# A second single-row fetcher for layer one: ScalarE takes tile 1 of each group, SP's fetches wait for one tile only

## The chip, the core and the metric

The kernel runs on one core of a Trainium2 chip. The time is the device time of the whole program in microseconds; the kernel before takes 3446.54 us, the median of 3 runs (3445.03 to 3447.77). The engines of the core are TensorE (PE), VectorE (DVE), ScalarE (ACT), GpSimd (POOL) and SyncE (SP). Each works through its own program in order, and they wait for one another on semaphores. PE, DVE, ACT and POOL compute; SP, ACT and POOL also issue DMA transfers.

## The reference

Two graph attention layers over 12,500 nodes and 200,000 edges plus one self loop for each node, then a dense layer.

```python
def gat_conv(x, src, dst, W, att_src, att_dst, bias, heads):
    h = (x @ W).reshape(N, heads, Fout)
    a_s = jnp.einsum('nhc,hc->nh', h, att_src)
    a_d = jnp.einsum('nhc,hc->nh', h, att_dst)
    e = jax.nn.leaky_relu(a_s[src] + a_d[dst], NEG_SLOPE)
    m = jax.lax.stop_gradient(jax.ops.segment_max(e, dst, num_segments=N))
    ex = jnp.exp(e - m[dst])
    denom = jax.ops.segment_sum(ex, dst, num_segments=N)
    alpha = ex / (denom[dst] + 1e-16)
    msg = h[src] * alpha[:, :, None]
    out = jax.ops.segment_sum(msg, dst, num_segments=N)
    return out.reshape(N, heads * Fout) + bias
...
user_vec = user_emb[user_idx]
g = gat_conv(service_emb, src, dst, W1, att_src1, att_dst1, b1, heads=2)
g = jax.nn.elu(g)
g = gat_conv(g, src, dst, W2, att_src2, att_dst2, b2, heads=1)
ctx = g[context_idx].reshape(batch, -1)
return jnp.concatenate([user_vec, ctx], axis=1) @ fc_w + fc_b
```

## The kernel before

The kernel runs in stages. `weights_and_sort` sorts the edges by target node. `sum_messages` with the stage name "layer1" does the first layer, a second call with "layer2" the second, `finish_nodes` and `dense_layer` the rest. The change touches layer one only.

In layer one the sorted edges are cut into 26 groups of 64 tiles (`ROWS`), each of 128 edges. A tile needs one row of `table1` (69 floats, 276 bytes) for each of its 128 edges; the rows go to the 128 partitions of column `r` of the buffer `fetched`. The buffer holds two groups: even groups in columns 0 to 63, odd groups in columns 64 to 127. So the rows of group g take the places of those of group g-2. In the code `half` is 0 for an even group and 1 for an odd one, and `i` counts pairs of groups.

Who fetches:

- POOL fetches tiles 1 to 63 of each group, with one indirect DMA of 128 rows for each tile (L1379). Before the first it waits until group g-2 is summed (semaphore `summed`) and its row numbers are copied (`rows_copied`).
- SP fetches tile 0 of each group row by row. It loads 32 row numbers at a time into registers (L1407, four loads) and issues a DMA of one row for each (L1411, 128 of them). The row numbers come from a list in DRAM that an earlier stage wrote (`singles`, L597); SP fetches two groups' lists at a time (L1401). Before the first row of group g it waits, as POOL does, until group g-2 is summed.

What is done with a group:

- PE waits until all rows have landed, then turns the scores (L1435, four transposes).
- DVE and PE work out the running maxima (L1528 to L1593), ACT the exponentials (L1486, L1487) and two copies (L1489, L1491); PE turns the weights (L1449, L1451) and ACT copies them (L1495).
- For each of the 64 tiles DVE writes a weighted one-hot matrix (L1620), PE multiplies it with the fetched rows (L1456), and DVE adds the product to the accumulator `acc` (L1602). `summed` counts the products. It starts at 128, so that 128 + 64g + n means: groups before g are summed, and n tiles of group g.
- From group 3 (`LAG`) to the last, one chunk of 512 finished nodes is updated beside the tiles: PE at tiles 4 to 10, 18 to 24 and 40 to 43 (L1084, L1106), DVE ahead of fixed tiles (L1139 after tile 36's work), ACT in between: `parts` (L1145, L1146) when DVE has written its input (L1132), `copy_rows` (L1155, L1156) when PE has made the rows, then a store from ACT's queue (L1162). DVE's L1139 waits for L1146, so that what keeps ACT from L1145 can keep DVE from its tiles.

Semaphores, the loops' bodies and the order in them are written out by hand; nothing plans or reorders. `each_run` runs pair 0 and pair 1 unrolled, pairs 2 to 11 in a loop, and pair 12 unrolled (`last=True`).

Of the kernel before, what the change touches and what calls it, by code (L numbers as in the profile page):

```python
# [25 lines left out]
I32 = mybir.dt.int32  # L26
# [5 lines left out]
P = 128  # L32
# [525 lines left out]
def index_tiles(nc, dram, keep, m, scratch, ps_free, rows_now, rows_copied):  # L558
# [35 lines left out]
    def sync_marks(sp):  # L594
        sp.wait_ge(rows_ready, len(parts))
        for half in range(2):
            sp.dma_start(dram["singles"].rearrange("(b t) e -> t b e", t=2)[half:half + 1],  # L597
                         singles[half * ROWS:half * ROWS + 1, :, :]).then_inc(singles_out, 16)
        for half in range(2):
            for x in range(3):  # L600
                sp.dma_start(keep["marks"][:, x, half::2, :], marks[half * ROWS:(half + 1) * ROWS, x]
                             ).then_inc(marks_in, 16)
# [19 lines left out]
    def vector(dve):  # L622
        v = nc.vector
        mine = Steps(dve, step)
        for n, (lo, hi) in enumerate(parts):
# [17 lines left out]
            for half in range(2):  # L643
                of = slice(half * ROWS, half * ROWS + 1)
# [617 lines left out]
def sum_messages(nc, table, keep, marks, acc, heads, stage, rows, always, meanwhile=None, update=None, general=None,  # L1262
# [5 lines left out]
    with ExitStack() as stack:  # L1268
# [8 lines left out]
        own_loop = m.sbuf("own_loop", [rows, heads, P])  # L1277
# [10 lines left out]
        top = m.sbuf("top", [rows, heads, P])  # L1288
        dst_score = m.sbuf("dst_score", [rows, heads, P])
# [33 lines left out]
        alone = 1 if meanwhile else 0  # L1323
        if alone:
            single_rows = m.sbuf("single_rows", [1, 2, P], I32)
            list_in = m.sem("list_in")
# [43 lines left out]
        def _(pool):  # L1370
            if meanwhile:
                meanwhile["gpsimd"](pool)
            def two_groups(i, chunks, last=False):
                for half in range(2):
# [3 lines left out]
                    for r in range(half * rows + alone, (half + 1) * rows):  # L1378
# [13 lines left out]
        def _(sp):  # L1392
            if meanwhile:
                meanwhile["sync"](sp)
            if update:
# [3 lines left out]
                def two_groups(i):  # L1399
                    for half in range(2):  # L1400
                        sp.dma_start(single_rows[:, half, :], dram_singles[bass.ds(2 * i + half, 1), :]  # L1401
                                     ).then_inc(list_in, 16)
                    wait_alone(sp, list_in, 32 * i + 32, sp_passed)
                    for half in range(2):
                        wait_alone(sp, summed, (2 * i + half + 1) * rows, sp_passed)
# [15 lines left out]
        def _(pe):  # L1421
# [4 lines left out]
            def two_groups(i, chunks, last=False):  # L1426
                for half in range(2):
# [4 lines left out]
                    wait_alone(pe, landed[half], (i + 1) * (16 * (rows - alone)), pe_passed)  # L1432
# [40 lines left out]
        def _(act):  # L1473
# [7 lines left out]

            def two_groups(i, chunks, last=False, skipped=0):
                for half in range(2):
                    group = 2 * i + half
                    act.wait_ge(exponents_ready, group + 1)
# [9 lines left out]
                    nc.scalar.copy(weights_now[:, :, :], turned_weights).then_inc(weights_copied, 1)  # L1495
                    if chunks[half]:
                        update["loop"]["scalar"](act, group - LAG)

# [431 lines left out]
def declare(nc):  # L1930
# [9 lines left out]
    for name, shape, dt in (("keys", [1 + P * COLS], I32), ("singles", [GROUPS, P], I32), ("granules", [GRANULES, GRANULE], I32), ("rank_of", [P * P, 1], I32),  # L1940
# [91 lines left out]
```

## Time and profile before

| | us |
|---|---|
| median of 3 runs | 3446.54 |
| the profiled execution | 3446.13 |
| its span, from first to last instruction | 3444.3 |
| PE busy | 2001.0 (58%) |
| DVE busy | 2563.7 (74%) |
| ACT busy | 160.4 (5%) |
| POOL busy | 1866.8 (54%) |
| POOL, indirect fetches of both layers (L1379), 1766 | 1707.9 |
| ACT from the first exponentials of layer one to the last (L1486) | 593.03 to 2569.78 |

The page counts as busy only what an engine computes (and POOL's indirect DMAs). Instructions that issue a DMA from SP or ACT, register loads and branches are not in these shares: SP has none, though it issues 3328 single-row fetches, and ACT's 5% leave out what its queue does.

### The profile page before, as it was taken

The numbers are of one execution on the slowest core, as the hardware profiler recorded it, in microseconds if no ns is written. First come the engines' busy times: TensorE is split into PE (matmuls) and PEld (weight loads), VectorE is DVE, ScalarE is ACT, GpSimd is POOL, SyncE is SP. The second block draws the span as 40 slices with busy tenths as digits, with TensorE's granted clock in tenths as the row PEclk, the third lists the DMA queues.
The fourth block names the chain that finished last, engine by engine and source line by source line (L and its number), as shares of the span: only waits on it lengthen the run. The fifth ranks groups of instructions, "written<-read, shape, count | busy, mean of one in ns | idle before, by whom it ended". The sixth has DMA issues, their size and how long they took to land. (4 is left out here: it accounts for less than half of the span.)

```text
span 3444.3 us, 45457 instructions
## 1 busy us (share of the span) xinstructions
PE 2001.0 (58%) x8007; PEld 1183.2 (34%) x8008; DVE 2563.7 (74%) x6024; ACT 160.4 (5%) x434; POOL 1866.8 (54%) x1934
## 2 busy tenths in 40 slices
PE   1221113665666655566666666555565246999999
PEld 1211101222232222223232322222233124888887
DVE  9999987777788877777887788777777355555554
ACT  0000002000000000000000000000000000100000
POOL 1410047777777777777777777777772753300000
PEclk6555555887888877778787788777787567999999
DMA  2100021111112111111111111111110116845544
GB/s 95 41 0 0 0 59 37 30 30 30 31 32 33 31 31 31 31 31 31 31 31 31 31 33 31 32 31 31 31 23 9 28 22 181 228 202 239 232 185 194
DMA packets 114074, 212.14 MB, mean 62 GB/s; under 512 B 67270, under 2 KB 70458, under 8 KB 101238
## 3 DMA queue, kind: packets, MB, share of 16 engines
q0 software_dynamic: 61184, 64.57, 12.7%
q1 hardware_dynamic: 38496, 123.94, 9.3%
q10 hardware_dynamic: 14096, 20.85, 1.8%
q14 instruction: 256, 2.10, 0.2%
q8 instruction: 42, 0.69, 0.1%
HBM read 94.66 MB, written 113.17 MB: 60 GB/s over the span
## 5 line engine op out<-in xcount | busy, mean ns | idle before, releaser
L1379 POOL DMA_INDIRECT layer_fetched<-table,layer_rows_now x1766 | 1707.9, 967 | 608.4 <-issue 535.4
L1456 PE MATMUL layer_ps_sum<-layer_onehot,layer_fetched 128*65 128x256 f32 (+1 forms) x3584 | 1171.0, 433 | 331.5 <-DVE layer_onehot L1620 265.6
L1620 DVE SCALAR_TENSOR_TENSOR layer_onehot<-layer_ps_weights,layer_places_now,layer_weights_now 128x256 f32<-128x256 f32 (+1 forms) x1792 | 821.4, 461 | 35.1 <-issue 34.0
L1456 PEld LDWEIGHTS layer_ps_sum<-layer_onehot,layer_fetched 128*65 128x65 f32 x3584 | 430.2, 152 | 950.6 <-DVE layer_onehot L1620 904.5
L1602 DVE TENSOR_TENSOR graph_acc<-graph_acc,layer_ps_sum 65x256 f32 (+1 forms) x1792 | 711.8, 397 | 48.6 <-PE layer_ps_sum L1456 30.3
L1851 DVE TENSOR_TENSOR dense_results<-dense_ps,dense_fc_b 128x500 f32<-128x500 f32 x400 | 271.3, 678 | 251.1 <-PE dense_ps L1906 251.1
L1906 PE MATMUL dense_ps<-dense_w_high,dense_x_low 128*128 128x500 f32 x800 | 312.4, 390 | 0.0
L1906 PE MATMUL dense_ps<-dense_w_high,dense_x_high 128*128 128x500 f32 x800 | 311.6, 390 | 0.0
L1906 PE MATMUL dense_ps<-dense_w_low,dense_x_high 128*128 128x500 f32 x800 | 311.5, 389 | 0.0
L1435 PE MATMUL layer_ps_scores<-all_ident,layer_fetched 128*64 128x128 f32 (+1 forms) x112 | 29.5, 413 | 314.4 <-DMA layer_fetched<-table,layer_rows_now 314.4
L1532 DVE TENSOR_TENSOR layer_own_loop<-layer_ps_scores,graph_marks 64x256 f32<-64x256 f32 (+1 forms) x30 | 11.9, 398 | 222.2 <-PE layer_ps_scores L1435 222.2
L1906 PEld LDWEIGHTS dense_ps<-dense_w_low,dense_x_high 128*128 128x128 f32 x800 | 150.9, 189 | 30.8
L1906 PEld LDWEIGHTS dense_ps<-dense_w_high,dense_x_high 128*128 128x128 f32 x800 | 150.8, 189 | 30.3
L1906 PEld LDWEIGHTS dense_ps<-dense_w_high,dense_x_low 128*128 128x128 f32 x800 | 150.7, 188 | 30.7 <-DVE dense_x_low L1838 0.2
L390 PE MATMUL sort_turned<-all_ident,sort_key_a 128*128 128x128 f32 x112 | 25.0, 416 | 222.5 <-DVE sort_key_a L532 222.5
L854 POOL IOTA layer_wanted<- 128x34 f32 x1 | 0.2, 178 | 267.9 <-POOLq L133 267.9
L1435 PEld LDWEIGHTS layer_ps_scores<-all_ident,layer_fetched 128*64 128x64 f32 (+1 forms) x112 | 14.8, 158 | 328.4 <-issue 326.5
L293 POOL DMA_INDIRECT all_ranks<-rank_of,sort_idx x48 | 54.3, 1131 | 126.8 <-DMA rank_of<-sort_rank 112.5
L1449 PE MATMUL layer_ps_weights<-all_ident,layer_z 64*128 64x64 f32 (+1 forms) x56 | 12.7, 321 | 167.5 <-ACT layer_z L1487 167.5
L1617 DVE TENSOR_TENSOR graph_acc<-graph_acc,layer_ps_small 65x2 f32 (+1 forms) x30 | 4.6, 154 | 129.7 <-issue 129.7
L390 PEld LDWEIGHTS sort_turned<-all_ident,sort_key_a 128*128 128x128 f32 x112 | 22.7, 225 | 224.7 <-DVE sort_key_a L532 224.7
L1120 DVE RECIPROCAL graph_nodes_now<-graph_nodes_now 128x512 f32<-128x512 f32 x24 | 80.5, 3353 | 0.8
(326 smaller groups left out, 1886.7 us busy)
## 6 DMA issues: line engine op xcount, KB each, us to landing
out<-dense_results SPq DMA_DIRECT2D x80, 1250.0 KB, 4.4
layer_fetched<-table SPq DMA_DIRECT2D x3328, 0.3 KB
layer_fetched<-table,layer_rows_now POOLq DMA_INDIRECT x1766, 2.5
dense_raw<-in_L_rec_fc_w ACTq DMA_DIRECT2D x4, 2500.0 KB, 12.8
dense_fc_b<-in_L_rec_fc_b ACTq DMA_DIRECT2D x5, 1250.0 KB, 13.1
table<-sort_table SPq DMA_DIRECT2D x1, 3369.1 KB
sort_nodes<-in_L_rec_service_emb SPq DMA_DIRECT2D x1, 3125.0 KB
sort_table<-in_L_rec_service_emb SPq DMA_DIRECT2D x1, 3125.0 KB
```

What stands on the lines that cost most here:

```text
L293: nc.gpsimd.indirect_dma_start(keep["ranks"][:, c:c + 1], None, dram["rank_of"], bass.IndirectOffsetOnAxis(ap=idx[:, c:c + 1], axis=0)).th ...
L390: last = nc.tensor.transpose(out, inp, ident[:, :])
L1120: nc.vector.reciprocal(nodes[:, 0, 0:blocks * P], nodes[:, 0, 0:blocks * P]).then_inc(inverted, 1)
L1379: nc.gpsimd.indirect_dma_start(fetched[:, r, :], None, table, bass.IndirectOffsetOnAxis(ap=rows_now[:, r:r + 1], axis=0)).then_inc(landed[ ...
L1435: t = nc.tensor.transpose(ps_scores[:, c, :], fetched[:, tiles, LOADS + c], ident[:, :])
L1449: nc.tensor.transpose(turned_weights[:, h, :], weight[:, h, :], ident[0:rows, 0:rows])
L1456: nc.tensor.matmul(ps_sum[r % SLOTS][0:LOADS, 0:heads * P], fetched[:, half * rows + r, 0:LOADS], onehot[:, r % SLOTS].rearrange("p h c -> ...
L1532: mine.did(v.tensor_tensor(own_loop[:, :, :], ps_scores[:, heads:both, :], marks[:, 2, at_marks, :].to_broadcast([rows, heads, P]), ALU.add))
L1602: v.tensor_tensor(to, to, ps_sum[q % SLOTS][0:LOADS, 0:heads * P].rearrange("p (h c) -> p h c", h=heads), ALU.add).then_inc(added, 1)
L1620: v.scalar_tensor_tensor(out=onehot[:, r % SLOTS, :, :], in0=lane_close.unsqueeze(1).to_broadcast([P, heads, P]), scalar=places_now[:, r:r ...
L1851: v.tensor_tensor(results[:, t % ring, piece(s)], ps[s][:, 0:cols], fc_b[:, slot, piece(s)], ALU.add).then_inc(biased, 1)
L1906: q = nc.tensor.matmul(ps[s][:, 0:cols], a[:, k, own], b[:, slot, k, piece(s)], start=(n == 0), stop=(n == len(terms) - 1))
```

## The change

ACT fetches tile 1 of groups 2 to 25, row by row as SP does for tile 0. It issues the fetch for group g+2 while it is at group g: 64 rows after the copy of the weights, once two tiles of group g are summed, and 64 rows behind its part of the node update. Each group also has a DMA of its own for the list of row numbers, issued ahead of the wait for the exponentials. POOL fetches 62 tiles of these groups instead of 63, and PE waits for one semaphore more. SP's fetch of tile 0 of group g waits for the first tile of group g-2 instead of all its 64. The list in DRAM holds two tiles for each group. `own_loop` shares its room with `top`. For groups 0 and 1 POOL fetches 63 tiles as before.

```diff
-            sp.dma_start(dram["singles"].rearrange("(b t) e -> t b e", t=2)[half:half + 1],
-                         singles[half * ROWS:half * ROWS + 1, :, :]).then_inc(singles_out, 16)
+            sp.dma_start(dram["singles"].rearrange("(b t) x e -> t x b e", t=2)[half],
+                         singles[half * ROWS:half * ROWS + 2, :, :]).then_inc(singles_out, 16)
...
-                of = slice(half * ROWS, half * ROWS + 1)
+                of = slice(half * ROWS, half * ROWS + 2)
...
-        own_loop = m.sbuf("own_loop", [rows, heads, P])
+        own_loop = top
...
+        def own_second(i):
+
+            return 1 if alone and not (isinstance(i, int) and i == 0) else 0
...
-                    for r in range(half * rows + alone, (half + 1) * rows):
+                    for r in range(half * rows + alone + own_second(i), (half + 1) * rows):
...
-                        wait_alone(sp, summed, (2 * i + half + 1) * rows, sp_passed)
+                        wait_alone(sp, summed, (2 * i + half) * rows + 1, sp_passed)
...
-                    wait_alone(pe, landed[half], (i + 1) * (16 * (rows - alone)), pe_passed)
+                    if own_second(i):
+                        wait_alone(pe, second_landed[half], i * (16 * P), pe_passed)
+                        wait_alone(pe, landed[half], i * (16 * (rows - 2)) + 16 * (rows - 1), pe_passed)
+                    else:
+                        wait_alone(pe, landed[half], (i + 1) * (16 * (rows - alone)), pe_passed)
...
+            def list_second(group, half):
+
+                act.dma_start(second_rows[:, half, :], dram_singles[bass.ds(group, 1), 1, :]).then_inc(second_in, 16)
+
+            def fetch_second(half, part):
+                e = part * REG_BATCH
+                _, batch = nc.values_load_multi_w_load_instructions(
+                    second_rows[0:1, half, e:e + REG_BATCH], engines=[mybir.EngineType.Activation], min_val=0, max_val=NODES,
+                    skip_runtime_bounds_check_because="rows are nodes or the one beyond")
+                for n, at in enumerate(batch):
+                    act.dma_start(fetched[e + n:e + n + 1, half * rows + 1, :], table[bass.ds(at, 1), :]
+                                  ).then_inc(second_landed[half], 16)
...
+                    ahead = alone and not last
+                    if ahead:
+                        list_second(group + 2, half)
                     act.wait_ge(exponents_ready, group + 1)
...
                     nc.scalar.copy(weights_now[:, :, :], turned_weights).then_inc(weights_copied, 1)
+                    if ahead:
+                        wait_alone(act, second_in, 16 * group + 16, act_passed)
+                        wait_alone(act, summed, (group + 2) * rows + 2, act_passed)
+                        fetch_second(half, 0)
+                        fetch_second(half, 1)
                     if chunks[half]:
                         update["loop"]["scalar"](act, group - LAG)
+                    if ahead:
+                        fetch_second(half, 2)
+                        fetch_second(half, 3)
```

What stands in a row on POOL, in the loop over pairs 2 to 11 of layer one, before the change (`layer_fetched` is the buffer of rows, `table` is `table1`, `layer_rows_now` holds the row numbers):

```order
L1051 ISA
L1379 DMA layer_fetched<-table,layer_rows_now 128x69 [waits layer1_summed,layer1_rows_copied]
L1379 DMA layer_fetched<-table,layer_rows_now 128x69 x62
L1031 ISA
L1379 DMA layer_fetched<-table,layer_rows_now 128x69 [waits layer1_summed,layer1_rows_copied]
L1379 DMA layer_fetched<-table,layer_rows_now 128x69 x62
L1051 REGISTER_ALU
```

and in the same place after it:

```order
L1051 ISA
L1388 DMA layer_fetched<-table,layer_rows_now 128x69 [waits layer1_summed,layer1_rows_copied]
L1388 DMA layer_fetched<-table,layer_rows_now 128x69 x61
L1031 ISA
L1388 DMA layer_fetched<-table,layer_rows_now 128x69 [waits layer1_summed,layer1_rows_copied]
L1388 DMA layer_fetched<-table,layer_rows_now 128x69 x61
L1051 REGISTER_ALU
```

Each group has one indirect DMA less, and the waits stand where they stood. On ACT, in the same loop, from the exponentials of an even group (L1486) to the node update's store (L1162), before:

```order
L1486 ACTIVATE layer_factor<-layer_old 1x2 [waits layer1_exponents_ready]
L1487 ACTIVATE layer_z<-layer_z 64x256
...
L1495 COPY layer_weights_now<-layer_ps_weights 128x128 [waits layer1_weights_turned]
L1144 REGISTER_ALU
L1145 ACTIVATE graph_nodes_now<-graph_nodes_now,all_b 128x512 [waits update_below_ready]
L1146 ACTIVATE graph_nodes_now<-graph_nodes_now 128x512
...
L1155 COPY update_rows_now<-graph_ps_node 128x4x64 [waits update_stored]
...
L1162 DMA table<-update_rows_now 128x4x67
L1486 ACTIVATE layer_factor<-layer_old 1x2 [waits layer1_exponents_ready]
```

and after (the fetch's rows L1508, a register step and a DMA, come 32 times behind each L1504, the load of 32 row numbers; `layer_second_rows` is the list):

```order
L1527 COPY layer_weights_now<-layer_ps_weights 128x128 [waits layer1_weights_turned]
L1031 ISA
L1031 REGISTER_ALU [waits layer1_second_in]
L1504 TENSOR_LOAD layer_second_rows [waits layer1_summed]
L1508 ISA
L1508 DMA layer_fetched<-table 1x69
...
L1145 ACTIVATE graph_nodes_now<-graph_nodes_now,all_b 128x512 [waits update_below_ready]
...
L1162 DMA table<-update_rows_now 128x4x67
L1504 TENSOR_LOAD layer_second_rows
...
L1500 DMA layer_second_rows<-singles 1x128
L1518 ACTIVATE layer_factor<-layer_old 1x2 [waits layer1_exponents_ready]
```

Two loads and 64 fetches stand between the weights' copy and L1145, and as many between the store and the next group's list and exponentials.

## Rows read from the trace of the kernel before

**Rows 1.** The page, costliest groups: busy, mean ns, then idle before and its releaser.
```profile
L1379 POOL DMA_INDIRECT layer_fetched<-table,layer_rows_now x1766 | 1707.9, 967 | 608.4 <-issue 535.4
L1435 PE MATMUL layer_ps_scores<-all_ident,layer_fetched 128*64 128x128 f32 (+1 forms) x112 | 29.5, 413 | 314.4 <-DMA layer_fetched<-table,layer_rows_now 314.4
```
**Rows 2.** Waits of PE, 580 to 2640 us: total us, times, longest.
```profile
PE layer_ps_scores L1435 <- DMA layer_fetched<-table,layer_rows_now: 229.2, 26, 14.0
```
**Rows 3.** Line L1379, 460 to 2560 us: min/median/max ns; then what ended its idle time.
```profile
L1379 POOL DMA_INDIRECT layer_fetched<-table,layer_rows_now x1638: 940/944/4969, 468.8 to 2553.8; - x182
  issue: 497.0, 1630
```
**Rows 4.** Timeline of POOL, PE and DVE about one group's start: start us, us.
```profile
1205.05 0.94 POOL L1379 DMA_INDIRECT layer_fetched<-table,layer_rows_now  x1 [0.30 <-PE layer_ps_sum L1456]
...
1283.76 0.94 POOL L1379 DMA_INDIRECT layer_fetched<-table,layer_rows_now  x1 [0.30 <-PE layer_ps_sum L1456]
...
1288.76 0.94 POOL L1379 DMA_INDIRECT layer_fetched<-table,layer_rows_now  x1 [0.30 <-issue]
1290.01 0.94 POOL L1379 DMA_INDIRECT layer_fetched<-table,layer_rows_now  x1 [0.30 <-issue]
...
1291.38 1.05 PE L1435 MATMUL layer_ps_scores<-all_ident,layer_fetched 128*64 128x128 f32 x4 [7.81 <-DMA layer_fetched<-table,layer_rows_now]
```
**Rows 5.** Time to landing of L1379's transfers.
```profile
DMA to landing us min/median/max: 2.3/2.5/3.4
```
**Rows 6.** Timeline of ACT over one group.
```profile
1224.33 0.20 ACT L1486 ACTIVATE layer_factor<-layer_old 1x2 f32<-1x2 f32 x1 [33.06 <-DVEq L1594]
...
1225.77 0.27 ACT L1495 COPY layer_weights_now<-layer_ps_weights 128x128 f32<-128x128 f32 x1 [0.66 <-PE layer_ps_small L1451]
1257.53 0.72 ACT L1145 ACTIVATE graph_nodes_now<-graph_nodes_now,all_b 128x512 f32<-128x512 f32 x1 [31.49 <-DVE graph_nodes_now L1132]
1258.15 0.61 ACT L1146 ACTIVATE graph_nodes_now<-graph_nodes_now 128x512 f32<-128x512 f32 x1
1269.40 0.37 ACT L1155 COPY update_rows_now<-graph_ps_node 128x256 f32<-128x256 f32 x1 [10.64 <-PE graph_ps_node L1106]
...
1270.01 0.38 ACTq L1162 DMA_DIRECT2D table<-update_rows_now  x1
1302.96 0.20 ACT L1486 ACTIVATE layer_factor<-layer_old 1x2 f32<-1x2 f32 x1 [33.12 <-DVEq L1594]
```
**Rows 7.** The first products of that group on PE, and DVE's L1139.
```profile
1229.14 3.25 PE L1456 MATMUL layer_ps_sum<-layer_onehot,layer_fetched 128*65 128x256 f32 x7 [3.40 <-DVE layer_onehot L1620]
...
1263.00 0.67 DVE L1139 SCALAR_TENSOR_TENSOR graph_nodes_now<-graph_nodes_now 128x512 f32<-128x512 f32 x1
```
**Rows 8.** Timeline of SP's queue, one group's single rows; its register loads; its steps.
```profile
1207.29 58.79 SPq L1411 DMA_DIRECT2D layer_fetched<-table  x128
...
L1407 SPq TENSOR_LOAD <-layer_single_rows x4: 2030/2120/2132, 1205.1 to 1251.1; - x4
...
L1411 SPq FUSED_REGOPS  x3328: 37/37/37, 501.4 to 2530.9; - x196
L1411 SPq MOVE layer_fetched<-table x3328: 29/29/37, 501.5 to 2531.0; - x196
L1411 SPq DMA_DIRECT2D layer_fetched<-table x3328: 217/218/297, 501.6 to 2531.1; - x196
```
**Rows 9.** ACT's and SP's own steps of one form (L1162), and SP's list (L1401).
```profile
L1162 ACTq DMA_DIRECT2D table<-update_rows_now x23: 378/383/440, 876.1 to 2616.8; - x23
L1162 ACTq FUSED_REGOPS  x20: 42/43/43, 954.8 to 2456.3; - x20
L1162 SPq DMA_DIRECT2D table<-update_rows_now x1: 437/437/437, 2647.2 to 2647.2; - x1
L1401 SPq DMA_DIRECT2D layer_single_rows<-singles x26: 217/232/1254, 494.6 to 2375.3; - x26
```
**Rows 10.** SP's register loads of 500 to 623 us, and ACT's 1 MB store among them.
```profile
L1407 SPq TENSOR_LOAD <-layer_single_rows x8: 2031/2124/4056, 499.3 to 608.7; - x8
...
L851 ACTq DMA_DIRECT2D granules<-graph_acc x1: 377/377/377, 530.4 to 530.4; - x1
```
**Rows 11.** DMA queues, 1290 to 1305 us: packets, MB, share of 16 engines; issues.
```profile
q0 software_dynamic: 384, 0.42, 17.5%
q1 hardware_dynamic: 64, 0.01, 0.4%
...
layer_fetched<-table SPq DMA_DIRECT2D x33, 0.3 KB
```

More of the change, by code:

```diff
@@ L1323, in sum_messages @@
         alone = 1 if meanwhile else 0
+        def own_second(i):
+            return 1 if alone and not (isinstance(i, int) and i == 0) else 0
         if alone:
             single_rows = m.sbuf("single_rows", [1, 2, P], I32)
+            second_rows = m.sbuf("second_rows", [1, 2, P], I32)
+            second_in = m.sem("second_in")
+            second_landed = [m.sem("second_landed_even"), m.sem("second_landed_odd")]
+            act_passed = m.sem("act_passed")
             list_in = m.sem("list_in")
@@ L1400, in two_groups @@
                     for half in range(2):
-                        sp.dma_start(single_rows[:, half, :], dram_singles[bass.ds(2 * i + half, 1), :]
+                        sp.dma_start(single_rows[:, half, :], dram_singles[bass.ds(2 * i + half, 1), 0, :]
                                      ).then_inc(list_in, 16)
@@ L1480, in _ @@
                 update["first"](act, "scalar")
+            if alone:
+                act.wait_ge(meanwhile["singles_out"], 32)
+            def list_second(group, half):
[8 more added lines that the diff above has]
+                                  ).then_inc(second_landed[half], 16)
             def two_groups(i, chunks, last=False, skipped=0):
@@ L1939, in declare @@
     d["out"] = nc.dram_tensor("out", [BATCH, NODES], F32, kind="ExternalOutput").ap()
-    for name, shape, dt in (("keys", [1 + P * COLS], I32), ("singles", [GROUPS, P], I32), ("granules", [GRANULES, GRANULE], I32), ("rank_of", [P * P, 1], I32),
+    for name, shape, dt in (("keys", [1 + P * COLS], I32), ("singles", [GROUPS, 2, P], I32), ("granules", [GRANULES, GRANULE], I32), ("rank_of", [P * P, 1], I32),
                             ("table1", [LOOP_PARTS * P, ROW1], F32),
```

## The prediction
> **What bounds the kernel now.** I read the costliest groups first, then the waits of PE, then one group's timeline on every engine. The page's two rows on the fetch say most [rows 1]: POOL spends 1707.9 us on indirect DMAs, and PE's idle time ahead of the score transposes (L1435) ends each time with a DMA. In layer one that is 229.2 us over 26 groups [rows 2]. POOL itself waits for nothing: of 1638 DMAs, 1630 start behind "issue", its own gap between two of them [rows 3]. The two rows marked with PE as releaser lie 63 DMAs apart and their gap is the same 0.30 us, so that wait cost nothing [rows 4]. They give POOL's pace: 1283.76 - 1205.05 = 78.71 us for 63, or 1.249 us each, of which 0.94 is work. The last DMA of a group starts at 1288.76, lands 2.5 us later [rows 5], and PE starts at 1291.38 [rows 4]. So layer one runs at POOL's pace from group 1 on. PE was idle for 7.81 us by then: it had ended its products at 1283.57, so the buffer that POOL needs at 1290.01 for the next group had been free for 6.4 us.
>
> ACT has 5% of busy time, but what counts for this change is when it must be where. Its cycle runs from 1224.33 to 1302.96 [rows 6], 78.6 us. It waits 31.49 us ahead of L1145, 10.64 ahead of L1155 and 33.12 ahead of the next exponentials. Those three gaps are the room for 128 fetches.
>
> **The change part by part.**
>
> *POOL, 24 DMAs fewer* (groups 2 to 25). 24 x 1.249 = 30.0 us, all on the path as long as POOL stays the bound. A group takes 78.71 x 62/63 = 77.46 us. PE's idle time shrinks to 6.6 us, and the buffer's slack to 5.2, so the summing chain doesn't take over by itself.
>
> *SP's earlier start.* Its 128 rows take from 1205.1 (first load) to 1207.29 + 58.79 = 1266.08, so 61.0 us, and PE needs them at 1291.38 [rows 8, 4]. The wait removed was covered by 25 us. Now SP starts some 75 us earlier: nothing. What changes is whom it runs beside. It starts at the first tile of group g-2, which is also when ACT starts.
>
> *ACT's first 64 rows.* ACT may start when two tiles are summed: the first product starts at 1229.14 and seven take 3.25 us [rows 7], so at 1230.1. The trace has no single-row fetch on ACT. The nearest row is SP's: half of 61.0 is 30.5 us, which makes 0.41 us for a row, of which its three steps show 37 + 29 + 218 ns. ACT's register step takes 43 ns where SP's takes 37, while its DMA of equal form takes 383 ns against 437 [rows 9]; I charge the 6 ns and not the gain, so 30.9 us. End: 1261.05. L1145 started at 1257.53, so it is 3.5 us late, and L1146 ends at 1262.4 instead of 1258.8. DVE needs that at 1263.00 for L1139 [rows 7]. It fits with 0.6 us to spare. Past that point each us on ACT is a us on DVE.
>
> *ACT's second 64 rows.* The store ends at 1270.4 as before [rows 6]. Then 30.9 us, to 1301.3; the list's DMA about 0.4 (217 ns [rows 9], with its register steps and gaps); the loop's branch and the waits 0.2. ACT is free at 1301.9, that is 77.6 us into its cycle, against POOL's 77.46. So ACT ends level with POOL, about 0.15 us over. No row excludes a faster ACT, which would gain nothing beyond POOL's pace.
>
> *The register load behind the store.* SP's load of 32 numbers takes 2.12 us, except one of 4.056 us in the stretch where ACT's 1 MB store runs [rows 10]. ACT's third load starts right behind its own store of 134 KB. Bounds: 0 and 1.9 us; since the store is an eighth of the size, I take 0.2.
>
> *The rest.* PE's one wait more stands among waits that end later. `own_loop` in the room of `top` is written and read on DVE alone, in the order it had. The longer list's copies and store come once, before the groups: under 1 us. DMA engines: 33 rows of SP take 0.4% of 16 engines in 15 us, 29 ns each [rows 11], so twice as many don't load them.
>
> *Sum.* POOL's 30.0, less ACT's lateness of 0.15 + 0.2 = 0.35 us in the 21 groups with a node update that also fetch (3 to 23), 7.4 us. Groups 0 to 2 have no update and 40 us to spare. Net 22.6. The profiled execution took 3446.1 (its span 3444.3, with 1.8 us around it), 0.4 below the median of the runs: 3446.1 - 22.6 = 3423.5, so 3423. If ACT just keeps up it is 3416.
>
> **The rivals.**
>
> *The two queues get in each other's way (slower).* In the trace SP and ACT never issue streams at once. For: each DMA instruction is 218 ns of a 410 ns cycle, so if two streams can't be in it together, a pair takes 436 ns where each alone takes 410 to 416. ACT's first 64 run wholly beside SP: 64 x 0.022 = 1.4 us more, so L1146 ends at 1263.8 and DVE is 0.8 late. SP's stretch, stretched too, is 61 x 436/410 = 64.9 us, until 1294.5: of ACT's second 31 us some 24 are beside it, 1.1 us more. ACT's cycle is 77.6 + 0.8 + 1.1 = 79.5, with the load's 0.2 79.7, and it bounds: 1.0 above today's 78.71 over 21 groups, +21, less 3.7 for the groups without an update: 3463. It decides from 1.1 us of delay in a group (78.71 - 77.6). Against: two streams that alternate can fall into step within 410 ns, if the exclusive part is under 205. The mildest form costs nothing. The worst, a descriptor path that is busy for all of the 0.41 us, gives 256 x 0.41 = 105 us a group, 26 more than now over 24 groups: about 4075. Nothing in SP's rows tells how much of the cycle is exclusive.
>
> The Trainium skill bears on this (Perfetto Trace Analysis, section on the HWDGE DMA instruction): one descriptor generator is shared by the two issuing sequencers and locked for exclusive use, and the wait for the lock is inside the instruction's reported time. That speaks for the rival; no row here shows a lock wait, and the length of the part under the lock isn't told. By the rule with all 218 ns under the lock the sum would be 3463, without it 3423.
>
> *ACT costs what POOL gains (no change).* ACT's steps a little dearer than SP's, 10 ns more on each of 128, or the load behind the store near its 1.9 us bound: 0.9 to 1.3 us late, 3442 to 3450.
>
> *The fetch was hidden anyway (no change).* Then POOL's missing DMA would become its own wait for `summed`. Against: the 6.4 us of slack and PE's wait in all 26 groups. 3446.
>
> *It doesn't do what it says.* The wait counts could keep ACT's fetch for a group from ending before PE needs it. By the times above it ends some 70 us ahead. Left at nothing.
>
> **How the numbers follow.** The forecast, 3413 to 3428: 0.50. ACT late by 0.5 to 1.1 us a group, 3428 to 3440: 0.18. No change, all causes: 0.12. Queues in each other's way, 3453 and above: 0.20. Faster 0.68, same 0.12, slower 0.20; 0.2% is about 7 us, which is what a measurement of this kernel can tell from no change. The range 3413 to 3452 leaves out the slower cases. The likeliest case's own range is 3413 to 3428.
>
> **What would show it.** Right: POOL at 1.249 us and 62 DMAs in a group; ACT's L1486 coming every 77.5 to 77.9 us; its wait ahead of L1145 gone; PE's idle time ahead of L1435 at 6.3 to 6.6 us; DVE's L1139 not waiting. Wrong in the first rival's way: ACT's or SP's DMA instructions longer than 218 ns while the other's run, DVE waiting ahead of L1139, ACT's exponentials without a wait ahead of them, and POOL waiting for PE's `summed`. Wrong in the second's: the third register load on ACT well over 2.3 us. The prediction falls if ACT's 64 rows take more than 32 us.

## The result, and the profile after

The changed kernel takes 3438.12 us in the median of 9 runs (3436.98 to 3441.45), beside 3447.2 for the kernel before in 9 runs on the same chips: a ratio of 0.9975, 95% interval 0.9965 to 0.9984. That is 8.6 us less (ratio times 3447), where 23 were forecast. The sign and the range held; the size was off by more than half. All ratios below are to the kernel before on the same chip; chips differ by a few us, so versions are compared by ratio, and "us" made from a ratio is on a base of 3447.

The waits after, 580 to 2640 us, of PE, ACT and POOL (engine, line waited at, what for: total us, times, longest):

```profile
ACT layer_factor L1518 <- issue: 626.6, 19, 34.5
...
PE layer_ps_weights L1462 <- ACT layer_z L1519: 234.4, 26, 12.1
...
PE layer_ps_scores L1448 <- DMA layer_fetched<-table,layer_rows_now: 114.6, 25, 13.7
...
POOL layer_fetched L1388 <- PE layer_ps_sum L1469: 17.4, 11, 3.5
```

Read against [rows 2]: PE's wait for POOL's transfers has fallen from 229.2 to 114.6 us, and POOL now waits for PE, 17.4 us in 11 places. The exponentials (L1518) stand behind "issue" in 19 groups: no other engine is waited for, ACT itself came late. So ACT is the bound in most groups, and PE and POOL wait behind it. Below, a cycle is the time from one group's exponentials to the next group's, and +46 means 46 us into it.

ACT over one group, with the end of the group before it (start us, us, engine, line):

```profile
1217.85 1.01 ACTq L1508 DMA_DIRECT2D layer_fetched<-table  x3
1221.74 0.25 ACTq L1500 DMA_DIRECT2D layer_second_rows<-singles  x1
1222.10 0.20 ACT L1518 ACTIVATE layer_factor<-layer_old 1x2 f32<-1x2 f32 x1 [34.43 <-issue]
...
1231.29 27.44 ACTq L1508 DMA_DIRECT2D layer_fetched<-table  x64
1258.85 0.72 ACT L1145 ACTIVATE graph_nodes_now<-graph_nodes_now,all_b 128x512 f32<-128x512 f32 x1 [35.04 <-PE layer_ps_sum L1469]
...
1267.57 0.44 ACTq L1162 DMA_DIRECT2D table<-update_rows_now  x1
1270.71 27.96 ACTq L1508 DMA_DIRECT2D layer_fetched<-table  x64
1298.85 0.23 ACTq L1500 DMA_DIRECT2D layer_second_rows<-singles  x1
1299.13 0.20 ACT L1518 ACTIVATE layer_factor<-layer_old 1x2 f32<-1x2 f32 x1 [31.72 <-issue]
```

The fetches cost what was forecast: L1145 starts 36.75 us into the cycle (36.7 forecast). But compare the two places where a group's fetches end. At 1298.67 the list follows within 0.2 us, and the cycle is 77.03 us. At 1218.86 the list comes only 2.9 us later, and that cycle (from 1141.96) was 80.14 us. The code of ACT's loop holds two groups; every second group ends with the loop's turn (its jump back to the start of its code), and the turn is those 2.9 us. The ten passes have nine such jumps, behind groups 5, 7, ... 21. Over groups 6 to 22 the cycles alternate between 77 to 79 and 80 to 81.4 us; their mean is 79.03, before it was 79.05. Up to group 6 the cycles are together 2.0 us shorter than before, and the last two, where no turn is left, together 6.1 us. The change turned one bound into another of the same length.

### The profile page after: what moved, and what is told of

It reads as the page before. It is cut to its first block and busy times, and to the rows that moved or that the text cites. A ratio compares the mean times of both kernels' runs of the same rounds, so it can differ in the third digit from the quotient of the medians.

```text
span 3435.3 us, 54933 instructions
## 1 busy us (share of the span) xinstructions
PE 1997.9 (58%) x8007; PEld 1186.4 (35%) x8008; DVE 2565.9 (75%) x6024; ACT 160.5 (5%) x434; POOL 1853.7 (54%) x1910
## 5 line engine op out<-in xcount | busy, mean ns | idle before, releaser
L1572 DVE TENSOR_TENSOR layer_top<-layer_ps_scores,graph_marks 64x256 f32<-64x256 f32 (+1 forms) x30 | 11.7, 390 | 124.9 <-PE layer_ps_scores L1448 124.3
L1462 PEld LDWEIGHTS layer_ps_weights<-all_ident,layer_z 64*128 64x128 f32 (+1 forms) x56 | 8.1, 198 | 251.4 <-issue 251.4
```

What stands on the lines that cost most here:

```text
L1462: nc.tensor.transpose(turned_weights[:, h, :], weight[:, h, :], ident[0:rows, 0:rows])
L1572: mine.did(v.tensor_tensor(own_loop[:, :, :], ps_scores[:, heads:both, :], marks[:, 2, at_marks, :].to_broadcast([rows, heads, P]), ALU.add))
```

## The experiments

**Which part of ACT's cycle binds?** First the early stretch. The register load of the first 32 rows is put ahead of the wait for the summed tiles:

```diff
                         wait_alone(act, second_in, 16 * group + 16, act_passed)
+                        batch = load_second(half, 0)
                         wait_alone(act, summed, (group + 2) * rows + 2, act_passed)
-                        fetch_second(half, 0)
+                        issue_second(half, 0, batch)
```

> ScalarE's first load of 32 row numbers (2.25 us) stands ahead of its wait for two summed tiles instead of behind it; nothing else differs from the changed kernel. Theory A (what binds in the changed kernel is ScalarE's second stretch, from its store to the next exponentials, with the loop's turn at the end of every second group): the first stretch becomes 2.2 us shorter but ends in the wait for PE's rows (6.9 us idle ahead of the copy), so no change, 3435 to 3441 us. Theory B (the first stretch binds, by way of DVE's wait for the exponentials of the node update): 2.2 us in each of 21 groups, 3395 to 3420 us, POOL's pace of 77.5 us a group being the floor.

Measured: 3441.44 us, ratio 0.9979 (0.997 to 0.9989), as the changed kernel. L1145 starts 2.1 us earlier (+34.5 to +34.9 instead of +36.7 to +37.0), and the store goes out at +45.5 to +47.3, as without the edit. Two us in the early stretch are worth nothing; what binds is the store and what stands behind it.

**The loop's turn.** ACT's loop body holds two pairs of groups in place of one, so that it jumps back four times instead of nine:

```diff
+                with act.Fori(1, (pairs - 1) // 2) as j:
+                    two_groups(2 * j, (True, True))
+                    two_groups(2 * j + 1, (True, True))
```

> ScalarE's loop over pairs 2 to 11 holds two pairs in its body, so it turns 5 times instead of 10; the same instructions otherwise. Theory A: the intervals between exponentials alternate between 77.1 and some 80.7 us because the turn costs 2.9 us behind the last fetch; five turns fewer give 5 x 2.9 = 14 us, 3422 to 3428 us, and three of four intervals near 77 to 78 us. Rival (the long interval belongs to even groups whatever the loop does, as by SP's list and fetches being paired too): no change, 3435 to 3441 us, alternation kept.

Measured: 3437.1 us, ratio 0.9967 (0.9955 to 0.9978). A miss: 10 us more were expected and some 3 came. The long cycles are now one in four, but the ones without a turn went from 77.6 us in the mean (groups 6 to 22) to 78.4 (groups 8 to 23), as the store goes out later, at +46.4 or more in 14 of those 16 groups. I then had all turns of the full groups written out:

```diff
-            each_run(act, runs, two_groups)
+                each_run(act, runs[:2], two_groups)
+                for i in range(2, pairs - 1):
+                    two_groups(i, (True, True))
+                each_run(act, runs[3:], two_groups)
```

> The changed kernel with ACT's ten full turns of layer one (pairs 2 to 11) written out one after the other, so that ten turns of its loop go and nothing else. In the changed kernel the turn stands at 2.9 us (end of the fetches to the list's issue), once in two groups, and ACT is what sets the cycle. Theory A (the turn's price is bare, and the clock sets the rest): without the turn a cycle is the store's end at +46.3 to +47 us and a tail of 31.6 us, 78.0 to 78.6 us, against a mean of 79.05 now; over 20 groups 9 to 21 us less: 3417 to 3429 us. Naive version of it: ten turns of 2.9 us, all gained: 3409 us. Rival B (a turn saved is given back by a later store, as the run with two pairs in a turn looked): no change, 3435 to 3441 us.

Measured: 3433.5 us beside a before of 3453.4 on that chip, ratio 0.9941 (0.9924 to 0.9957), that is 3427 on the common base: inside theory A, far from the naive 3409. The waits say why:

```profile
ACT layer_factor L1518 <- DVEq L1640: 981.8, 26, 77.5
...
PE layer_ps_scores L1448 <- DMA layer_fetched<-table,layer_rows_now: 225.1, 26, 14.3
```

ACT waits for DVE ahead of its exponentials in all 26 groups, PE for POOL's DMA in all 26, as it did before. ACT is out of the way, POOL is the bound again. The step from the changed kernel is 0.9975 - 0.9941 = 0.0034, 12 us (about 7 either way by the two intervals): 1.3 us for each of the nine turns of 2.9, as the rest lies under POOL's cycle. It isn't the price of the turns alone. In no_turn the store went out at +45.4 to +45.6 in every group with an update, and later in about half of the groups of the changed kernel; how the 12 us divide between turns and late stores was not tried. And the cycle is 78.5 us, not the 77.46 of the forecast: the POOL term was wrong as well.

**What is POOL's part worth with ACT out of the way?** Without ACT's fetches, PE's wait for them and the list; the second tile of groups 2 to 25 holds older rows:

```diff
-                        wait_alone(pe, second_landed[half], i * (16 * P), pe_passed)
...
-                    ahead = alone and not last
+                    ahead = False
```

> The changed kernel without any fetch of ACT: ACT loads no register and issues no row and no list in layer one, and PE doesn't wait for that tile, so the second tile of groups 2 to 25 holds rows of an older group (this part of the computation is left out). POOL fetches 62 tiles in a group, as in the changed kernel. This is what POOL's 24 DMAs fewer are worth with ACT out of the way. Theory A (POOL's pace falls by the phase in which DVE's copies meet POOL's descriptors, whoever else issues DMAs): a spacing of 1.258 to 1.263 us, a cycle of 78.0 to 78.3 us, 3424 to 3430 us. Theory B (POOL's pace falls because ACT's DMAs are issued at once with it): a spacing of 1.249 to 1.254 us as before, a cycle of 77.5 us, 3415 to 3419 us.

Measured: 3432.73 us beside 3453.41, ratio 0.9943 (0.9927 to 0.996), POOL's spacing 1.263 us on the mean of 600 to 2480 us, where the kernel before has 1.254. Taking 24 fetches from POOL, with nothing put elsewhere, gives 20 us (6 either way), not 30; and a kernel whose ACT issues 3072 fetches (no_turn) is as fast. The spacing is theory A's: ACT's DMAs do not disturb POOL's. Something else lengthens them. POOL and DVE in one group of this run:

```profile
1486.77 0.94 POOL L1388 DMA_INDIRECT layer_fetched<-table,layer_rows_now  x1 [0.31 <-issue]
1488.02 1.45 POOL L1388 DMA_INDIRECT layer_fetched<-table,layer_rows_now  x1 [0.31 <-issue]
...
1488.17 0.48 DVE L1132 TENSOR_SCALAR graph_nodes_now<-graph_nodes_now,all_b 128x512 f32<-128x512 f32 x1
...
1489.77 0.95 POOL L1388 DMA_INDIRECT layer_fetched<-table,layer_rows_now  x1 [0.30 <-issue]
...
1494.56 0.68 DVE L1139 SCALAR_TENSOR_TENSOR graph_nodes_now<-graph_nodes_now 128x512 f32<-128x512 f32 x1
...
1494.78 1.28 POOL L1388 DMA_INDIRECT layer_fetched<-table,layer_rows_now  x1 [0.30 <-issue]
```

Two fetches are long, one with each of DVE's update steps L1132 and L1139, and each ends 0.82 us after that step's end (1489.47 against 1488.65, 1496.06 against 1495.24). In no_turn, the same two steps:

```profile
1490.89 1.11 POOL L1388 DMA_INDIRECT layer_fetched<-table,layer_rows_now  x1 [0.30 <-issue]
...
1491.40 0.48 DVE L1132 TENSOR_SCALAR graph_nodes_now<-graph_nodes_now,all_b 128x512 f32<-128x512 f32 x1
...
1497.31 1.67 POOL L1388 DMA_INDIRECT layer_fetched<-table,layer_rows_now  x1 [0.31 <-issue]
...
1497.48 0.68 DVE L1139 SCALAR_TENSOR_TENSOR graph_nodes_now<-graph_nodes_now 128x512 f32<-128x512 f32 x1
```

Again 1498.98 against 1498.16, 0.82 us. The same holds over the groups with an update in all of these traces. A fetch that starts up to 0.35 us ahead of L1132 is 0.35 to 0.7 us longer and ends 0.82 us behind it; one from 0.35 to 0.56 ahead is 0.03 to 0.2 longer and ends 0.12 behind it; none from 0.6 to 0.8 is longer. With L1139 it is 0.65 to 0.98 for one up to 0.4 ahead, and 0.3 to 0.45 for one that starts 0.1 to 0.25 behind it. It works the other way too: where L1132 starts 0.57 to 0.67 us behind a fetch's start, the fetch is not longer, but L1132 takes 0.52 to 0.62 us instead of 0.48 and ends 0.25 us behind the fetch. In the kernel before, in 17 of 21 groups L1139 came 0.46 to 0.75 us behind a fetch's start, at 0.06 us or less, and L1132 lengthened a fetch in 10 of 21, by 0.14 to 0.67 us. In pool_62_alone L1132 came 0.08 to 0.28 us behind one in 19 of 21 groups (0.44 to 0.63 us each), and L1139's next fetch was held 0.33 to 0.35 us in 19.

**Is that the cause? Moving one step.** In no_turn, L1139 goes behind the next tile's weights on DVE:

```diff
+                    if chunk:
+                        update["loop"]["after_onehot"](dve, r, group - LAG)
                     if r >= 2:
                         add_run(r - 2)
```

> The run without turns (no_turn), with one DVE instruction put one place later in each group: the update's last step on DVE (L1139) now stands behind the next tile's weight tile instead of ahead of it. Nothing is left out and no engine's work changes. In no_turn L1139 starts 0.17 to 0.20 us behind a POOL fetch in 20 of 21 groups, and that fetch takes 0.73 to 0.75 us longer than the others; L1132 starts 0.35 to 0.5 us behind one and costs 0.03 to 0.2. Theory A (a POOL fetch is held up while L1132 or L1139 runs, if it starts from some 0.35 us before to 0.5 us after that instruction): L1139 starts 0.58 us behind a fetch instead, in the harmless stretch, the long fetch goes, 21 x 0.74 = 15.5 us less than no_turn: a ratio to the kernel before of 0.988 to 0.991 (no_turn had 0.9941), 3406 to 3416 us beside a before of 3447; POOL's mean spacing 1.253 us. Rival B (POOL's pace falls for another reason, such as the DMA queues' state, and L1139 is only a bystander): the long fetches stay at +39 us, ratio 0.993 to 0.995.

Measured: 3432.21 us beside 3447.07, ratio 0.9955 (0.9938 to 0.9972). Outside theory A, just above B's number, so by the time alone a miss. In the trace the groups fell into two kinds that mostly alternate, and both collide: L1132 now 0.0 to 0.09 us behind a fetch (0.36 to 0.45 us more) or with the next one 0.25 us more, L1139 0.15 to 0.19 behind (0.70 to 0.75 more) or the next one 0.42 to 0.45 more. The step did not come to stand where the expectation had put it; the whole group shifted against POOL's grid, L1132 too, which had not been moved. Moving one instruction did not set the phase. The run tells nothing against the collision and doesn't prove it.

**Taking away what collides.** From the version of the next paragraph (third_part_in_gap, 0.9936), the update's quotient and ReLU are kept in the PSUM bank, so that L1132 reads PSUM and L1139 has one input from PSUM and one from SBUF:

```diff
-        nc.vector.tensor_tensor(nodes[:, 0, 0:blocks * P], bank[:, 0:blocks * P], nodes[:, 0, 0:blocks * P], ALU.mult
+        nc.vector.tensor_tensor(bank[:, 0:blocks * P], bank[:, 0:blocks * P], nodes[:, 0, 0:blocks * P], ALU.mult
...
-        nc.vector.tensor_scalar(nodes[:, 1, 0:blocks * P], nodes[:, 0, 0:blocks * P], keep["b1"][:, 0:1], 0.0,
+        nc.vector.tensor_scalar(nodes[:, 1, 0:blocks * P], bank[:, 0:blocks * P], keep["b1"][:, 0:1], 0.0,
...
-                                       in1=nodes[:, 2, 0:blocks * P], op0=ALU.add, op1=ALU.add).then_inc(g_ready, 1)
+                                       in1=bank[:, 0:blocks * P], op0=ALU.add, op1=ALU.add).then_inc(g_ready, 1)
...
-        nc.scalar.activation(nodes[:, 2, 0:blocks * P], nodes[:, 0, 0:blocks * P], ACT.Relu, bias=keep["b1"][:, 0:1])
+        nc.scalar.activation(bank[:, 0:blocks * P], bank[:, 0:blocks * P], ACT.Relu, bias=keep["b1"][:, 0:1])
```

> The run with the third part's fetches in the gap (third_part_in_gap, ratio 0.9936, 3427.3 us), with the update's quotient and its ReLU kept in the update's PSUM bank in place of SBUF: L1132 then reads PSUM and writes SBUF, and L1139 has one input in SBUF and one in PSUM. Nothing is left out. Theory A (what holds POOL's fetch is a DVE instruction that works from SBUF alone; the Trainium skill, SBUF - State Buffer, section on who interferes with whom, names two such forms, the fast mode of tensor_scalar from SBUF to SBUF and an instruction with two SBUF inputs): no fetch of POOL over 1.0 us at +32 to +40 us in any group, whatever the phase, spacing 1.250 to 1.252 us, cycle 77.5 to 77.7 us against 78.15; 21 x 0.6 us less: ratio 0.989 to 0.991, 3408 to 3416 us beside a before of 3447. Rival B (any DVE instruction of that length does it): long fetches as in third_part_in_gap, ratio 0.993 to 0.995. Rival C (the PSUM reads cost DVE and PE more than the fetches give back): slower than third_part_in_gap, ratio over 0.995.

Measured: 3414.3 us (3413.95 to 3415.3) beside 3447.07, ratio 0.9905 (0.9888 to 0.9921): theory A. POOL's spacing is 1.253 us, just above the 1.252 of that theory. By the times alone the step from third_part_in_gap is 11 us, about 8 either way; what decides is the length of the fetches. The rows about the same two steps:

```profile
1483.18 0.94 POOL L1389 DMA_INDIRECT layer_fetched<-table,layer_rows_now  x1 [0.30 <-issue]
...
1483.52 0.74 DVE L1132 TENSOR_SCALAR graph_nodes_now<-graph_ps_node,all_b 128x512 f32<-128x512 f32 x1
...
1489.43 0.94 POOL L1389 DMA_INDIRECT layer_fetched<-table,layer_rows_now  x1 [0.30 <-issue]
...
1489.61 0.68 DVE L1139 SCALAR_TENSOR_TENSOR graph_nodes_now<-graph_nodes_now,graph_ps_node 128x512 f32<-128x512 f32 x1
```

L1139 starts 0.18 us behind a fetch, the place that cost 0.74 us in no_turn, and the fetch takes 0.94. In all 21 groups, with these steps at every phase, no fetch beside them is longer by more than 0.01 us. From 860 to 2400 us the two steps lengthen POOL's fetches by 6.0 us in the kernel before, by 15.5 in pool_62_alone, by 17.2 in no_turn and by nothing here. L1132 itself takes 0.74 us for 0.48, which costs nothing as POOL is the bound. This is shown, then: the step that works from SBUF alone holds POOL's descriptor writing, the same step through PSUM does not. The Trainium skill (SBUF - State Buffer, section on the two separate sides) has the rule for L1132's form: DVE and POOL share one port pair, a DVE operation in its fast SBUF-to-SBUF mode locks it for its whole length, and a DMA whose descriptors POOL writes waits until DVE's end. The trace agrees for L1132, which runs in 0.48 us from SBUF and 0.74 from PSUM, and shows the same of L1139, which has two SBUF inputs.

Two more readings of this run bear it out. DVE's one-hot step (L1664 here, 64 in a group) has one input in PSUM (`layer_ps_weights`) and one in SBUF; it runs beside 817 of the 1229 fetches from 860 to 2400 us, and these take 0.944 us in the median and 0.961 at most. And the steps ahead of a group's exponentials with two inputs in SBUF still hold fetches, though they are short:

```profile
902.99 0.42 DVE L1619 TENSOR_TENSOR layer_top<-layer_top,layer_back 64x256 f32<-64x256 f32 x1
903.10 1.13 POOL L1389 DMA_INDIRECT layer_fetched<-table,layer_rows_now  x1 [0.30 <-issue]
```

This fetch too ends 0.82 us after the step (904.23 against 903.41). All such steps come to some 4 us from 860 to 2400 us, which is part of what keeps the spacing at 1.253 instead of 1.249.

POOL's fetches in groups with an update, 860 to 2400 us (count | busy us, mean ns | idle us), of before, pool_62_alone, no_turn and update_through_psum in turn:

```profile
L1379 POOL DMA_INDIRECT layer_fetched<-table,layer_rows_now x1228 | 1166.4, 950 | 374.4 <-issue 372.6 <-PE layer_ps_sum L1456 1.8
```
```profile
L1388 POOL DMA_INDIRECT layer_fetched<-table,layer_rows_now x1219 | 1170.2, 960 | 371.9 <-issue 371.6 <-PE layer_ps_sum L1468 0.3
```
```profile
L1388 POOL DMA_INDIRECT layer_fetched<-table,layer_rows_now x1216 | 1168.9, 961 | 371.3 <-issue 371.3
```
```profile
L1389 POOL DMA_INDIRECT layer_fetched<-table,layer_rows_now x1229 | 1165.6, 948 | 374.9 <-issue 373.7 <-PE layer_ps_sum L1470 1.2
```

Busy and idle over the count: 1.255, 1.265, 1.267 and 1.253 us a fetch. Times 63 that is 79.0 us for the kernel before (my one group of [rows 4] had 78.71); times 62 it is 78.4, 78.5 and 77.7.

**Other ways to relieve ACT.** The third part's 32 fetches go into ACT's idle gap between L1146 and L1155:

```diff
     def loop_scalar(act, c, between=lambda: None):
         parts(act, c)
+        between()
         copy_rows(act, c)
```

> ScalarE's third part (one load and 32 fetches, 14.9 us) stands between the node update's exponentials and the copy of its rows, where it waited 6.9 us for PE; the fourth part stays behind the store. Theory A: ScalarE's cycle is some 72 us with the turn, so POOL's 62 x 1.249 = 77.5 us binds again: 24 x 1.249 = 30 us under the kernel before, 3413 to 3421 us, ScalarE waiting for DVE ahead of its exponentials by 4 us or more, and PE waiting for the DMA ahead of the score transposes in every group. Rival C: queues hindering each other would keep the time above 3425 us.

Measured: 3427.28 us (3426.02 to 3427.61), ratio 0.9936 (0.9919 to 0.9953). That is 6 us above the 3413 to 3421 expected, and by the time alone the rival's; but pool_62_alone has the same pace of POOL without any DMA of ACT's, so it is not the queues. The waits of its ACT and PE:

```profile
ACT layer_factor L1519 <- DVEq L1638: 830.4, 26, 78.0
PE layer_ps_scores L1449 <- DMA layer_fetched<-table,layer_rows_now: 205.7, 26, 14.6
```

The store goes out at +52 instead of +46, the list at +68 or +71: the turn is still there, and hidden. Like no_turn it ends at POOL's pace with its collisions, 1.261 us. The last 32 rows left out of ACT's part, a quarter less for ACT (tile 1 is then not complete, and PE waits for 96 rows):

```diff
-                        fetch_second(half, 3)
```

> The changed kernel with ScalarE fetching 96 of the 128 rows of tile 1: the last load and its 32 fetches, some 14.9 us behind the store, are left out, so 32 rows of that tile are stale. Theory A (ScalarE's stretch behind the store binds): its end falls from 31.6 us after the store to some 17, POOL binds, and the time falls from 3438 to that of the kernel with the third part in the gap, 3424 to 3430 us. If POOL's slower DMAs come from the number of fetches beside them, its spacing falls from 1.261 towards 1.254 us and the time to 3420 or less. Theory B (something else of the change binds, as DVE's wait for the exponentials): stays at 3435 or more.

Measured: 3423.36 us (3422.69 to 3431.36), ratio 0.9928 (0.9911 to 0.9944): as third_part_in_gap within the intervals, with POOL's spacing still at 1.263 us: fewer fetches beside POOL's don't make them faster. Four ways of taking ACT off the path give 0.9928 to 0.9943, so the floor they reach is POOL's.

One tile more off POOL, from third_part_in_gap, with tile 2 left out altogether (PE's wait is lowered to match):

```diff
-                    for r in range(half * rows + alone + own_second(i), (half + 1) * rows):
+                    for r in range(half * rows + alone + 2 * own_second(i), (half + 1) * rows):
```

> The kernel with the third part in the gap, POOL fetching 61 tiles instead of 62 in groups 2 to 25: tile 2's rows are not fetched and stale. If POOL alone binds that kernel, another 24 x 1.26 = 30 us go: 3394 to 3400 us. If ScalarE or the chain of sums is nearly as long (ScalarE was ready some 8 us ahead in each group, PE idle for 6 to 7 us ahead of the scores), part of it stays: above 3403 us.

Measured: 3392.34 us, ratio 0.9838 (0.9821 to 0.9854): another 34 us, about 8 either way, for 24 fetches (24 x 1.26 = 30 expected). With ACT's margin in hand POOL's count pays in full; in this run the mean pace fell a little too (1.261 to 1.259).

**The parts of the change that were costed at nothing.** SP's wait put back as it was, in the changed kernel; SP's new wait alone, in the kernel before; and the buffers alone (own_loop in top's room, second_rows present and unused), in the kernel before:

```diff
-                        wait_alone(sp, summed, (2 * i + half) * rows + 1, sp_passed)
+                        wait_alone(sp, summed, (2 * i + half + 1) * rows, sp_passed)
```

> SP's fetch of tile 0 waits again for all 64 tiles of the group whose place it takes; ScalarE's fetches stay. Theory A: SP has room either way, so no change, 3435 to 3441 us. Rival C (SP and ScalarE hinder each other while both issue; the change makes them start together): with SP starting some 25 us ahead of ScalarE the overlap is smaller, ScalarE's stretches get shorter by up to 1 us each and the time falls to 3425 or below.

```diff
-                        wait_alone(sp, summed, (2 * i + half + 1) * rows, sp_passed)
+                        wait_alone(sp, summed, (2 * i + half) * rows + 1, sp_passed)
```

> The kernel before with one edit: SP's fetch of tile 0 waits for one tile of the group whose place it takes instead of 64. No fetch on ScalarE, POOL fetches 63 tiles. Prediction's step: no change, within 0.2% of before (3440 to 3454 us). Rival (SP's fetches, moved against the group, are what makes POOL's DMAs slower in the changed kernel): POOL's mean spacing of 1.254 us in 600 to 2480 us rises to 1.26 or more, and the time by 0.006 x 63 x 24 = 9 us or more, since POOL binds here.

```diff
+        own_loop = top
+            second_rows = m.sbuf("second_rows", [1, 2, P], I32)
```

> The kernel before with own_loop in the room of top and the unused list buffer second_rows allocated, so that the tiles behind them stand at the changed kernel's addresses; no instruction differs otherwise. Theory (POOL's DMAs are slower in the changed kernel because they now meet DVE's instructions at other phases): addresses do nothing, time and POOL's mean spacing as before (1.254 us, within 0.2%). Rival (the addresses matter, for DVE's copies or POOL's descriptors): spacing 1.26 or more and about 10 us slower.

Measured: 3440.91 us, ratio 0.9974 (0.9964 to 0.9983), as the changed kernel; 3447.62, 0.9997 (0.9988 to 1.0007); 3448.69, 1.0003 (0.9993 to 1.0012). All three are nothing, as forecast.

## Why the prediction was right and wrong

The prediction's range held, and its likeliest case, 3413 to 3428, did not. 3438 lies in the case of ACT being late, which had 0.18, but not for the reasons given there (dearer steps, or a load near its 1.9 us bound): it is luck that the two wrong terms below still ended inside the range.

- **POOL, 24 fetches for 30.0 us: wrong by a third.** pool_62_alone gives 0.0057 x 3447 = 20 us. The prediction took the pace of one group that met no collision, 1.249 us [rows 4], and wrote the group as 62 times that, 77.46. The means are 1.255 with 63 and 1.265 to 1.267 with 62, as the two steps of DVE fell onto fetches. The warning stood in [rows 1, 3]: a mean of 967 ns beside a median of 944. Some fetches are longer, 28 of them over 1 us from 600 to 2560 us, and they should have been placed in the cycle.
- **"The loop's branch and the waits 0.2": the step that failed on ACT.** It measured 0.2 us where the body goes on and 2.8 to 2.9 us where it turns, behind every second group; with the late stores of the third point it cost 12 us in all. It could be seen in the kernel before, on SP, whose loop has the same shape; the list comes 2.87 us behind the last fetch (1266.08):

```profile
1263.85 2.23 SPq L1411 DMA_DIRECT2D layer_fetched<-table  x6
1268.95 0.66 SPq L1401 DMA_DIRECT2D layer_single_rows<-singles  x2
```

- **"The store ends at 1270.4 as before": the low end of a spread.** It went out at +45.5 to +47.3 us in groups 4 to 24 of the changed kernel, and at +45.6 to +46.5 before; the group of [rows 6] is near the low end. It goes with the clock that PE was granted while it made the tile sums: 9 us of the group from 1222.10 and of the one from 1379.93, in the changed kernel (us; PE, PEld, DVE, ACT, POOL busy; then the granted clock as a share of 2.4 GHz, a mean over stretches at 2.4 and at 1.2):

```profile
1244.10:1253.10 9.00, 8.63 (x41) 4.91 (x39) 8.92 (x25) 0.00 (x0) 6.71 (x8) 0.94 0.15 29
1401.93:1410.93 9.00, 8.79 (x38) 5.59 (x36) 7.85 (x22) 0.00 (x0) 6.87 (x8) 0.80 0.15 29
```

  At 0.94 DVE is busy for 8.92 of 9 us and the store goes at +45.5; at 0.80 PE holds DVE back (7.85) and it goes at +46.4. In groups 4 to 24 of the changed kernel the store is at +45.5 to +45.9 where the clock of this stretch is 0.85 or more, but for two at +46.5 with 0.86, and at +46.4 or later where it is 0.80 or less. While POOL was the bound nothing waited for the store. Once ACT was, each such us was in the time, and two_pairs_per_turn lost most of its turns' gain that way. What sets the clock of a stretch stays open.
- **ACT's lateness of 0.35 us in 21 groups, 7.4 us: not there as such.** Without the turns, and with its store at +45.5, ACT is ready at +77 us while POOL's real cycle is 78.5, so no_turn (0.9941) is not slower than pool_62_alone (0.9943).
- **Right:** the first 64 rows and L1145 at +36.7; DVE's L1139 not waiting; ACT's 64 rows with their two loads at 29.7 to 30.9 us (30.9 charged); SP's start and the buffers nothing; POOL's buffer free in time where POOL is the bound (0.6 us of waiting in all in no_turn, beside 17.4 in the changed kernel).
- **The load behind the store: right in kind, double in size.** In groups with an update it takes 2.52 us in the median where the first load takes 2.14, so 0.39 us and not 0.2.
- **The queue rival** did not come: with both queues issuing, ACT's DMA instruction takes 228 ns in the median and SP's 218, and where the other issues nothing 234 and 218. The means of ACT's are 238 and 234. The Trainium skill's lock (Perfetto Trace Analysis, section on the HWDGE DMA instruction) may be in it, but by these means at some 4 ns a DMA.

The sum in the end, by ratios on 3447: 20 us from POOL's fetches, less 12 for the turns and the late stores, is 8 us, beside 8.6 measured; the two terms are known to some 6 and 7 us either way.

The best version is update_through_psum, 3414.3 us: ACT's fetches spread over both gaps, and neither of DVE's large update steps from SBUF alone. It is 24 us faster than the changed kernel by the two medians (0.9905 against 0.9975).

## What to carry to other kernels

Before an engine that only waits is given work, lay its whole cycle beside the bound's, with the turn of its loop in it; read the turn from another engine whose loop has the same shape. Take the bound's pace as a mean over all groups and place the long ones in the cycle: if they lie beside another engine's instruction, taking work away shifts the phase and can bring more of them. Where POOL writes descriptors all the time, keep DVE's large steps off forms that work from SBUF alone.

## What the hardware showed

- A turn of a loop on ACT or SP, with these bodies, takes 2.8 to 3.0 us in the kernel before (SP) and 2.8 to 2.9 in the changed one (ACT), from the last DMA to the next instruction. How it divides was not tried.
- A POOL indirect DMA of 0.94 us that starts up to 0.35 us ahead of DVE's L1132 (0.48 us) or up to 0.4 us ahead of L1139 (0.68 us) ends 0.82 us after that step, up to 0.98 us late; through PSUM the same steps cost it nothing.
- The phase between POOL's grid and DVE's steps can hold from group to group when POOL is the bound: 19 of 21 groups of pool_62_alone had the same collision, and 20 of 21 in no_turn. It need not: in the kernel before, also bound by POOL, L1132 collided in 10 of 21.
- Removing a cost that an engine off the path had covered can return as another: with five of nine turns gone, the groups without one were 0.9 us longer in the mean.
